# Second attention: scores from a head's own 32 rows, two heads at a time, and value products for four heads at a time

## The chip, the cores and the metric

The kernel runs on one core of a Trainium2 chip. The metric is the time of one execution on the device, in microseconds (us). The engines are TensorE (PE; its weight loads are listed apart as PEld), VectorE (DVE), ScalarE (ACT), GpSimd (POOL) and the queue of SyncE (SP). Each runs its own instructions in order and waits on semaphores.

## The reference, cut to what matters

```python
x = x + window_attention(group_norm(x))      # "A": 16 heads of 32, windows of 64 tokens
t = x.reshape(16, 256, 128)                  # 16 images of 256 tokens
t = t + attention(layer_norm(t))             # "B": 8 heads of 16, each over the image's 256 tokens
t = t + experts(layer_norm(t))               # 8 experts, two for each token

def attention(x):
    q, k, v = split_heads(x @ w_qkv + b_qkv)             # 8 heads of 16 columns
    attn = softmax(einsum('bhqd,bhkd->bhqk', q, k) * 128 ** -0.5)
    return einsum('bhqk,bhkd->bhqd', attn, v) @ w_out + b_out
```

The change is in the second attention, B.

## The kernel before, in words

The work is a software pipeline over the 16 images. An iteration i runs eight stages on eight different images: X and G (normalisation, keys, queries and values of the first attention), A (first attention), M (its output projection, then t1 and the keys, queries and values of the second attention), Bm (second attention), R (its projection), L and K (router). Bm works on image i - 2. Each iteration has eight steps, n = 0 to 7, and each engine has its own list of what it does in each step, with semaphore waits. The order is written out by hand. Step n of Bm is head n.

A head of the second attention goes as follows. TensorE makes its scores in a PSUM bank, pSB for even heads and pSA for odd ones (L1178). VectorE takes the row maximum (L936). ScalarE does the exponential with its sum (L694). VectorE takes the reciprocal (L828) and GpSimd multiplies (L538). TensorE transposes the result into pTB two steps later (L1209) and ScalarE copies it to one of three buffers ptb (L708). When two heads are there, TensorE multiplies them with the values into pOB (L1225). A step also has one key or query chunk of image G on TensorE (L1137 to L1139), which goes to the one bank pG and must be copied out by ScalarE (L606, L611) before the next chunk. ScalarE's eviction of the values v0 (L653) comes in steps 0 and 4.

The scores are exact to float32 because queries and keys are held as a rounded part and a rest. q1 holds, for four heads, 64 rows of rounded queries and 64 rows of rests. The keys are block diagonal: `kbd1` has, for each head, a 128 x 256 block with only this head's rows filled. ScalarE and VectorE write the keys to `kst1` (L636, L927), and eight DMAs on SP's queue (L433) spread the heads to their blocks. Two buffers of `kbd1` are zeroed once by GpSimd (L505). A head's scores are four matmuls over all 128 rows: two halves of the queries by the two parts of the keys.

The first attention makes its scores in steps 0 and 4, for two row groups at a time, in the banks pSA and pTA (L1197), and VectorE adds the bias and moves them to pa (L951). These come behind head 0's and head 4's scores in TensorE's order, and behind their maximum in VectorE's. TensorE's first waits in a step of Bm are:

```python
if n == 0:
    pe.wait_ge(m_qlo, Bm.j + 1)
    pe.wait_ge(k1_dma[Bm.par], Bm.half * 128 + 128)
wait(pe, sb_exp, Bm.j * BU + (n - 1))
```

ScalarE's order in a step that bears on the change is: eviction of the values v0 (steps 0 and 4), exponential of A (odd steps), chunk eviction in odd steps, exponential of head n, chunk eviction in even steps, ptb of head n - 2, pta.

After the attention part the kernel runs the experts, from about 637 us on, which the change does not touch.

Of the kernel before, what the change touches and what calls it, by code (L numbers as in the profile page):

```python
# [6 lines left out]
B, C = 16, 128  # L7
TOK = 256
# [27 lines left out]
PTB_FREE = (-1, 0, -2, 1, 2, 3, 4, 5)  # L36
# [3 lines left out]
C0_DMAS, C1_DMAS, F_DMAS = (2 + NCH) * 16, 8 * 16, 16  # L40
# [39 lines left out]
def head_pair(J, prev, n):  # L80


    return steps_back(J, prev, n, 4) if n % 2 == 0 else []
# [29 lines left out]
def hybrid_kernel(nc, x_tok, x_ch, w0, wo0, bo0, pos, mask, ident_d, gmat_d, sel_d, iota_d,  # L113
# [5 lines left out]
    with ctx:  # L119
# [23 lines left out]
        bk1s = sb("bk1s", [C, 2])  # L143
        bv1s = sb("bv1s", [128, 2])
# [59 lines left out]
        wvl = sa_("wvl", [C, H0 * D0], f32r)  # L204
        w1h = sa_("w1h", [C, W1COLS], f32r)
# [21 lines left out]
        kst1 = sa_("kst1", [128, 2, 2, TOK], f32r)  # L227
        kbd1 = [sa_(f"kbd1_{p}", [128, 2, 2, 4, TOK], f32r) for p in range(2)]
# [11 lines left out]
        ptb = sa_("ptb", [128, 3, 2, TOK])  # L240
# [52 lines left out]
        z_half, z_kv, z_k1 = sem("z_half"), sem2("z_kv"), sem("z_k1")  # L293
# [12 lines left out]
        k1_dma = [sem("k1_dma0"), sem("k1_dma1")]  # L306
# [73 lines left out]
        def _(sp):  # L380
# [20 lines left out]
            sp.dma_start(bq1s[:, :], bq1).then_inc(d_c1, 16)  # L401
            sp.dma_start(bk1s[:, :], bk1).then_inc(d_c1, 16)
# [5 lines left out]
            def iteration(X, G, A, M, Bm, R, L, K):  # L408
# [63 lines left out]
        def _(pool):  # L472
# [13 lines left out]
            def iteration(X, G, A, M, Bm, R, L, K):  # L486
# [17 lines left out]
                if X is not None and X.j in (2, 3):  # L504
                    pool.memset(kbd1[X.par][:, :, :, :, :].bitcast(f32), 0.0).then_inc(z_k1, 1)  # L505
# [85 lines left out]
        def _(a):  # L591
# [8 lines left out]
            def iteration(X, G, A, M, Bm, R, L, K):  # L600
# [13 lines left out]
                for n in range(8):  # L614
# [14 lines left out]
                    if M is not None and n == 6:  # L629
# [3 lines left out]
                        wait(a, k1_dma[(M.par + 1) % 2],  # L633
                             (M.half + M.par) * 128 if M.j > 0 else 0)
                        for g in range(2):
                            last = a.activation(kst1[:, 0, g, :], pM[:, g * TOK:(g + 1) * TOK], ACT.Identity,  # L636
                                                bias=bk1s[:, g:g + 1])
# [20 lines left out]
                    if M is not None and n == 7:  # L658

                        a.wait_ge(m_q, M.j + 1)  # L660
                        if M.j == 0:
                            a.wait_ge(c_bq, 1)
# [825 lines left out]
```

## Time and profile before

| | us |
|---|---|
| median of three runs | 805.01 (804.28 to 808.56) |
| the profiled execution | 800.27 |
| its span | 798.3 |
| PE busy | 649.7 (81%) |
| DVE busy | 546.6 (68%) |
| ACT busy | 506.1 (63%) |
| POOL busy | 473.9 (59%) |
| mean granted TensorE clock | 0.923 of full speed |

Busy time is the union of an engine's instructions. A matmul's listed duration has its drain in it, so two that follow each other overlap in the listing, and the distance of their starts is what each costs in a stream. "Issue" as the end of a wait is one for which the profile shows no releasing instruction.

### The profile page before, as it was taken

The numbers are of one execution on the slowest core, as the hardware profiler recorded it, in microseconds if no ns is written. First come the engines' busy times: TensorE is split into PE (matmuls) and PEld (weight loads), VectorE is DVE, ScalarE is ACT, GpSimd is POOL, SyncE is SP. The second block draws the span as 40 slices with busy tenths as digits, with TensorE's granted clock in tenths as the row PEclk, the third lists the DMA queues.
The fourth block names the chain that finished last, engine by engine and source line by source line (L and its number), as shares of the span: only waits on it lengthen the run. The fifth ranks groups of instructions, "written<-read, shape, count | busy, mean of one in ns | idle before, by whom it ended". The sixth has DMA issues, their size and how long they took to land. (4 is left out here: it accounts for less than half of the span.)

```text
span 798.3 us, 19821 instructions
## 1 busy us (share of the span) xinstructions
PE 649.7 (81%) x6838; PEld 530.3 (66%) x6838; DVE 546.6 (68%) x1593; ACT 506.1 (63%) x1427; POOL 473.9 (59%) x524
## 2 busy tenths in 40 slices
PE   2687988989999998988989989887774099999910
PEld 2566867768777786776777778766553078888810
DVE  5666666768898888878888888895443245565622
ACT  3555868767778777777777787866561056666600
POOL 6354646554857768567676766756544416666645
PEclk9788999989999999999999999999796579999975
DMA  7002112130412304133140421403462113332248
GB/s 215 9 2 35 18 19 55 42 95 8 101 28 82 92 26 101 23 87 65 45 107 10 101 51 60 107 13 91 105 219 87 48 47 86 92 91 83 77 127 218
DMA packets 54217, 59.25 MB, mean 74 GB/s; under 512 B 10370, under 2 KB 49410, under 8 KB 53602
## 3 DMA queue, kind: packets, MB, share of 16 engines
q1 hardware_dynamic: 44918, 45.65, 23.0%
q0 software_dynamic: 4544, 9.38, 3.4%
q10 hardware_dynamic: 4656, 2.95, 1.3%
q8 instruction: 55, 0.90, 0.5%
q14 instruction: 44, 0.36, 0.1%
HBM read 36.00 MB, written 28.64 MB: 81 GB/s over the span
## 5 line engine op out<-in xcount | busy, mean ns | idle before, releaser
L538 POOL TENSOR_TENSOR pb<-pb,rcb 128x512 f32<-128x512 f32 x128 | 151.6, 1184 | 173.7 <-DVE rcb L828 173.1
L583 POOL DMA_INDIRECT ysl<-yo,dst x78 | 74.8, 958 | 61.7 <-DVE yo L1110 45.8
L1209 PE MATMUL pTB<-ident,pb 128*128 128x128 f32 x512 | 81.0, 282 | 13.0 <-ACT ptb L708 10.4
L694 ACT ACTIVATE pb<-pSB,mxb 128x256 f32<-128x256 f32 x128 | 59.6, 470 | 47.2 <-DVE mxb L936 46.6
L546 POOL TENSOR_TENSOR pa<-pa,rca 128x512 f32<-128x512 f32 x64 | 66.9, 1045 | 29.3 <-DVE rca L1001 29.3
L708 ACT ACTIVATE ptb<-pTB 128x512 f32<-128x512 f32 x128 | 77.3, 604 | 6.0 <-PE pTB L1209 4.3
L714 ACT ACTIVATE pta<-pTA 128x512 f32<-128x512 f32 x64 | 38.5, 602 | 65.3 <-PE pTA L1294 65.1
L694 ACT ACTIVATE pb<-pSA,mxb 128x256 f32<-128x256 f32 x128 | 59.9, 480 | 22.5 <-DVE mxb L936 22.4
L572 POOL DMA_INDIRECT slots<-rec,slot x64 | 63.2, 987 | 17.5 <-issue 16.8
L1225 PE MATMUL pOB<-ptb,v 128*32 128x256 f32 x512 | 72.2, 405 | 0.0
L1209 PEld LDWEIGHTS pTB<-ident,pb 128*128 128x128 f32 x512 | 58.8, 143 | 17.9 <-issue 12.8
L1178 PE MATMUL pSB<-kbd,q 128*128 128x256 f32 x256 | 46.5, 305 | 19.7 <-issue 17.9
L936 DVE TENSOR_REDUCE mxb<-pSB 128x2 f32<-128x512 f32 x64 | 43.8, 684 | 26.4 <-PE pSB L1178 26.1
L1084 DVE COPY xs<-pG 128x256 f32<-128x256 f32 x39 | 16.6, 424 | 58.0 <-PE pG L1363 58.0
L1178 PEld LDWEIGHTS pSB<-kbd,q 128*128 128x128 f32 x256 | 36.5, 195 | 28.2 <-issue 25.8
L979 DVE TENSOR_TENSOR pa<-pa,mxa 128x512 f32<-128x512 f32 x64 | 54.8, 856 | 0.3
L936 DVE TENSOR_REDUCE mxb<-pSA 128x2 f32<-128x512 f32 x64 | 43.9, 687 | 11.3 <-PE pSA L1178 9.7
L1269 PE MATMUL pOA<-pta,v 128*64 128x64 f32 x1024 | 45.8, 234 | 7.2 <-ACT t2f L676 6.0
L991 DVE TENSOR_REDUCE sma<-pa 128x8 f32<-128x512 f32 x64 | 43.7, 683 | 10.6 <-ACT pa L684 9.7
L1137 PE MATMUL pG<-xnh,w0h 128*128 128x256 f32 x120 | 41.3, 344 | 11.3 <-POOL xnl L560 5.6
L1269 PEld LDWEIGHTS pOA<-pta,v 128*64 128x64 f32 x1024 | 37.1, 143 | 18.5 <-issue 14.4
L1294 PE MATMUL pTA<-ident,pa 128*128 128x128 f32 x256 | 41.8, 288 | 8.5 <-POOL pa L546 6.9
(214 smaller groups left out, 1977.5 us busy)
## 6 DMA issues: line engine op xcount, KB each, us to landing
slots<-sel_dram SPq DMA_DIRECT2D x16, 1040.0 KB
kbd<-kst SPq DMA_DIRECT2D x128, 64.0 KB
xt<-slots SPq DMA_DIRECT2D x39, 130.0 KB, 2.2
xch<-x_ch_dram SPq DMA_DIRECT2D x4, 512.0 KB, 6.3
xt<-x_tok_dram SPq DMA_DIRECT2D x16, 128.0 KB, 2.9
xch<-t SPq DMA_DIRECT2D x16, 128.0 KB, 2.0
fw<-f_dram SPq DMA_DIRECT2D x1, 2048.0 KB, 9.2
yc<-ysl SPq DMA_DIRECT2D x8, 256.0 KB, 9.3
```

The source lines that it names most:

```text
L538: pool.tensor_tensor(pb[:, b, :, :], pb[:, b, :, :], rcb[:, b, :].unsqueeze(2).to_broadcast([128, 2, TOK]), ALU.mult).then_inc(sb_nrm, 1)
L546: pool.tensor_tensor(pa[:, u, :, :], pa[:, u, :, :], rca[:, b, :].unsqueeze(2).to_broadcast([128, 8, WIN]), ALU.mult).then_inc(sa_nrm, 1)
L572: pool.indirect_dma_start(slots, bass.IndirectOffsetOnAxis(ap=slot[:, K.par, k, s:s + 1], axis=0), rec[:, K.par, s, k, :], None).then_inc( ...
L583: pool.indirect_dma_start(ysl, bass.IndirectOffsetOnAxis(ap=dst[:, t % YB, n:n + 1], axis=0), yo[:, t % YB, n, :], None).then_inc(y_dma[t ...
L694: last = a.activation(pb[:, b, qc, :], (pSB, pSA)[n % 2][:, qc * TOK:(qc + 1) * TOK], ACT.Exp, bias=mxb[:, b, qc:qc + 1], accum_out=smb[:, ...
L708: a.activation(ptb[:, k % 3, :, :], pTB[:, :].rearrange("p (a b) -> p a b", a=2), ACT.Copy).then_inc(tb_ev, 1)
L936: v.tensor_reduce(mxb[:, b1, :], bank[:, :].rearrange("p (a k) -> p a k", a=2), AX.X, ALU.max, negate=True).then_inc(sb_max, 1)
L979: v.tensor_tensor(pa[:, u, :, :], pa[:, u, :, :], mxa[:, b, :].unsqueeze(2).to_broadcast([128, 8, WIN]), ALU.subtract).then_inc(sa_sub, 1)
L1178: mm = pe.matmul((pSB, pSA)[n % 2][:, qc * TOK:(qc + 1) * TOK], q1[:, Bm.par, n // 4, qc * 128:(qc + 1) * 128], kbd1[Bm.par][:, part, n // ...
L1209: mm = pe.transpose(pTB[:, kc * TOK + qc * 128:kc * TOK + (qc + 1) * 128], pb[:, k % PBUFS, qc, kc * 128:(kc + 1) * 128], ident[:, :])
L1225: mm = pe.matmul(pOB[r:r + PAD1, g * TOK:(g + 1) * TOK], v1[:, J.par, kc, h * PAD1:(h + 1) * PAD1], ptb[:, h % 3, kc, :], start=(kc == 0), ...
L1269: mm = pe.matmul(pOA[WIN * jj:WIN * jj + WIN, w * WIN:(w + 1) * WIN], v0[:, J.par, w, jj, u, :, :].rearrange("p a d -> p (a d)"), pta[:, u ...
```

## The change

Each head now has 32 rows of its own: 16 rows of rounded queries and 16 of rests. For this, the weights of queries and keys are copied once into a new order, `w1p`, and the biases are loaded with 16 small DMAs in place of two. The rounded part is made with a scale of 1 or 0 for each row (`is_low`), and VectorE then writes all 128 rows where it wrote the lower 64. Keys are written straight to `k1`, which has two buffers; `kst1`, `kbd1`, their 8 DMAs an image and the memsets are gone. The scores of heads n and n + 1 are issued together in even steps, after the transposes and the chunk, alternating between the two heads' row groups and banks. First-attention scores use pTB in place of pSA, so pTB's transposes wait for VectorE's add, and VectorE does these adds ahead of the head's maximum. There are six buffers ptb in place of three, and value products are issued for four heads together in steps 2 and 6.

```diff
-def head_pair(J, prev, n):
-    return steps_back(J, prev, n, 4) if n % 2 == 0 else []
+def four_heads(J, prev, n):
+    return [(x, k - QUAD + 1) for x, k in steps_back(J, prev, n, 3)] if n % QUAD == 2 else []
...
-            sp.dma_start(bq1s[:, :], bq1).then_inc(d_c1, 16)
-            sp.dma_start(bk1s[:, :], bk1).then_inc(d_c1, 16)
+            for r in range(4):
+                for t in range(2):
+                    rows, of_head = slice(PAD1 * r + D1 * t, PAD1 * r + D1 * t + D1), slice(64 * t + D1 * r, 64 * t + D1 * r + D1)
+                    sp.dma_start(bq1s[rows, :], bq1[of_head, :]).then_inc(d_c1, 16)
+                    sp.dma_start(bk1s[rows, :], bk1[of_head, :]).then_inc(d_c1, 16)
...
-                if M is not None:
-                    wait(sp, m_klo, M.j + 1)
-                    if M.j < 2:
-                        sp.wait_ge(z_k1, M.j + 1)
-                    for h in range(8):
-                        rows = slice(D1 * h, D1 * h + D1)
-                        sp.dma_start(kbd1[M.par][rows, :, :, h % 4, :].bitcast(f32), kst1[rows, :, :, :].bitcast(f32))\
-                          .then_inc(k1_dma[M.par], 16)
...
-                if X is not None and X.j in (2, 3):
-                    pool.memset(kbd1[X.par][:, :, :, :, :].bitcast(f32), 0.0).then_inc(z_k1, 1)
...
                         for g in range(2):
                             last = a.activation(q1[:, M.par, g, :], pM[:, g * TOK:(g + 1) * TOK], ACT.Identity,
-                                                bias=bq1x[:, g:g + 1])
+                                                scale=is_low[:, 0:1], bias=bq1l[:, g:g + 1])
...
-                    a.activation(w1s[:, 0:QK1], w1s[:, 0:QK1], ACT.Copy, scale=SCALE1).then_inc(c_w1s, 1)
+                    for k in range(2):
+                        for t in range(2):
+                            a.activation(w1p[:, k * QK1:(k + 1) * QK1].rearrange("p (g r t d) -> p g r t d", g=2, t=2, d=D1)
+                                         [:, :, :, t, :],
+                                         w1s[:, k * QK1:(k + 1) * QK1].rearrange("p (g t r d) -> p g t r d", g=2, t=2, d=D1)
+                                         [:, :, t, :, :], ACT.Copy, scale=(SCALE1, 1.0)[k])
+                    a.activation(w1p[:, 2 * QK1:], w1s[:, 2 * QK1:], ACT.Copy).then_inc(c_w1s, 1)
...
                 for n in range(8):
-                    if Bm is not None:
-                        if n == 0:
-                            pe.wait_ge(m_qlo, Bm.j + 1)
-                            pe.wait_ge(k1_dma[Bm.par], Bm.half * 128 + 128)
-                        wait(pe, sb_exp, Bm.j * BU + (n - 1))
...
                     if A is not None and n % 4 == 0:
...
-                        if Bm is not None:
-                            wait(pe, sb_exp, Bm.j * BU + n)
+                        for J, k in steps_back(Bm, R, n - 1, 2) if n else (() if R is None else ((R, 5),)):
+                            wait(pe, tb_ev, J.j * BU + k + 1)
                         for pr in range(2):
                             for c in range(NCH):
-                                for r, bank in ((u, pSA), (u + 1, pTA)):
+                                for r, bank in ((u, pTB), (u + 1, pTA)):
...
                     for J, k in steps_back(Bm, R, n, 2):
                         wait(pe, sb_nrm, J.j * BU + (k + 1))
                         wait(pe, tb_ev, J.j * BU + k)
+                        if A is not None and n % 4 == 0:
+                            pe.wait_ge(sa_add, A.j * AU + n // 2 + 1)
...
+                    if Bm is not None and n % 2 == 0:
+                        if n == 0:
+                            pe.wait_ge(m_qlo, Bm.j + 1)
+                        wait(pe, sb_exp, Bm.j * BU + n)
+                        for qc in range(2):
+                            for part in range(2):
+                                for h, bank in ((n, pSB), (n + 1, pSA)):
+                                    r, g = PAD1 * (h % 4), h // 4
+                                    mm = pe.matmul(bank[:, qc * TOK:(qc + 1) * TOK],
+                                                   q1[r:r + PAD1, Bm.par, g, qc * 128:(qc + 1) * 128],
+                                                   k1[r:r + PAD1, Bm.par, part, g, :],
+                                                   start=(part == 0), stop=(part == 1))
+                                    if qc == 1 and part == 1:
+                                        mm.then_inc(sb_mm, 1)
+                    for J, k in four_heads(Bm, R, n):
+                        wait(pe, tb_ev, J.j * BU + (k + QUAD))
...
                         for kc in range(2):
-                            for h in (k, k + 1):
+                            for h in range(k, k + QUAD):
```

## Rows read from the trace of the kernel before

**Rows 1.** The page: span of the profiled execution.

```profile
span 798.3 us, 19821 instructions
```

**Rows 2.** Windows: length, busy PE, PEld, DVE, ACT, POOL, clock, DMA share, GB/s.

```profile
72.30:103.39 31.09, 28.36 (x346) 24.12 (x347) 21.04 (x49) 22.77 (x70) 17.69 (x19) 0.89 0.15 23
103.39:511.66 408.27, 374.43 (x4644) 305.60 (x4645) 338.43 (x919) 310.39 (x945) 265.82 (x293) 0.99 0.24 60
511.66:544.01 32.35, 28.05 (x359) 22.39 (x359) 28.47 (x76) 21.76 (x65) 21.54 (x24) 0.95 0.29 74
241.46:274.55 33.09, 30.91 (x389) 25.35 (x389) 28.82 (x80) 25.87 (x80) 23.27 (x27) 1.00 0.26 65
```

**Rows 3.** Waits of PE, whole span: us in total, times, longest.

```profile
PE pSB L1178 <- issue: 17.9, 15, 3.0
...
PE pSB L1178 <- DMA kbd<-kst: 1.8, 1, 1.8
```

**Rows 4.** Timeline of SP: start, us, what.

```profile
335.10 5.10 SPq L433 DMA_DIRECT2D kbd<-kst  x8
```

**Rows 5.** Timeline of PE, steps 0 to 2 of one image.

```profile
243.19 0.66 PE L1209 MATMUL pTB<-ident,pb 128*128 128x128 f32 x4
243.66 0.36 PE L1137 MATMUL pG<-xnh,w0h 128*128 128x256 f32 x1
...
243.97 0.28 PE L1139 MATMUL pG<-xnl,w0h 128*128 128x256 f32 x1
244.18 1.06 PE L1225 MATMUL pOB<-ptb,v 128*32 128x256 f32 x8
245.20 0.66 PE L1294 MATMUL pTA<-ident,pa 128*128 128x128 f32 x4
245.61 0.72 PE L1178 MATMUL pSA<-kbd,q 128*128 128x256 f32 x4
246.17 0.28 PE L1137 MATMUL pG<-xnh,w0h 128*128 128x256 f32 x1
...
246.53 0.60 PE L1209 MATMUL pTB<-ident,pb 128*128 128x128 f32 x4
...
251.03 2.05 PE L1284 MATMUL pM<-wo0s,o 128*128 128x128 f32 x16
```

**Rows 6.** Timeline of ACT, the same image, steps 7 to 3.

```profile
240.74 0.59 ACT L708 ACTIVATE ptb<-pTB 128x512 f32<-128x512 f32 x1
241.22 0.60 ACT L619 ACTIVATE v<-pM 128x512 f32<-128x512 f32 x1
...
241.96 1.55 ACT L653 ACTIVATE v<-pG 64x256 f32<-64x256 f32 x4
243.54 0.47 ACT L694 ACTIVATE pb<-pSB,mxb 128x256 f32<-128x256 f32 x1
...
244.45 0.38 ACT L606 ACTIVATE k<-pG 128x256 f32<-128x256 f32 x1
244.72 0.60 ACT L708 ACTIVATE ptb<-pTB 128x512 f32<-128x512 f32 x1
...
254.05 0.83 ACT L626 ACTIVATE o<-pOB,bv1s 128x256 f32<-128x256 f32 x2
```

**Rows 7.** Timeline of DVE, the same image, steps 0 and 5.

```profile
243.30 0.69 DVE L951 TENSOR_TENSOR pa<-pSA,bias 128x512 f32<-128x512 f32 x1 [0.40 <-PE pTA L1197]
...
261.53 1.01 DVE L849 CAST ixf<-ix 128x4 f32<-128x4 uint32 x1
```

**Rows 8.** Windows of L1197 alone, step 4: length, busy PE, PEld, clock.

```profile
257.20:258.30 1.10, 1.04 (x64) 0.90 (x64) 1.00 0.00 0
```

**Rows 9.** The filling: SP and ACT timelines, and a window of PE.

```profile
14.37 0.43 SPq L401 DMA_DIRECT2D bq1s<-bq_dram  x1
...
22.26 0.41 ACT L720 ACTIVATE q<-q 128x256 f32<-128x256 f32 x1
...
25.00:47.00 22.00, 15.98 (x151) 0.61 0.00 1
```

More of the change, by code:

```diff
@@ L226, in hybrid_kernel @@
         q1 = sa_("q1", [128, 2, 2, TOK], f32r)
[L227 to L228 removed]
+        k1 = sa_("k1", [128, 2, 2, 2, TOK], f32r)
         v1 = sa_("v1", [128, 2, 2, H1 * PAD1])
@@ L239, in hybrid_kernel @@
         rcb = sa_("rcb", [128, PBUFS, 2])
-        ptb = sa_("ptb", [128, 3, 2, TOK])
+        ptb = sa_("ptb", [128, PTBUFS, 2, TOK])
         attention.close()
@@ L631, in iteration @@
                         a.wait_ge(m_k, M.j + 1)
-                        wait(a, k1_dma[(M.par + 1) % 2],
-                             (M.half + M.par) * 128 if M.j > 0 else 0)
+                        wait(a, sb_mm, (M.j - 1) * BU)
                         for g in range(2):
-                            last = a.activation(kst1[:, 0, g, :], pM[:, g * TOK:(g + 1) * TOK], ACT.Identity,
+                            last = a.activation(k1[:, M.par, 0, g, :], pM[:, g * TOK:(g + 1) * TOK], ACT.Identity,
                                                 bias=bk1s[:, g:g + 1])
@@ L706, in iteration @@
                         wait(a, tb_mm, J.j * BU + (k + 1))
-                        wait(a, ob_mm, J.j * BU + PTB_FREE[k])
-                        a.activation(ptb[:, k % 3, :, :], pTB[:, :].rearrange("p (a b) -> p a b", a=2),
+                        wait(a, ob_mm, J.j * BU + k + 1 - PTBUFS)
+                        a.activation(ptb[:, (J.j * BU + k) % PTBUFS, :, :], pTB[:, :].rearrange("p (a b) -> p a b", a=2),
                                      ACT.Copy).then_inc(tb_ev, 1)
@@ L932, in iteration @@
                         v.wait_ge(m_st, M.j + 1)
+                    if A is not None and n % 4 == 0:
+                        if A.j == 0 and n == 0:
+                            v.wait_ge(c_bias, 1)
+                        for u, bank in ((n // 2, pTB), (n // 2 + 1, pTA)):
+                            v.wait_ge(sa_mm, A.j * AU + (u + 1))
+                            wait(v, ta_mm, (A.j - 1) * AU + (u + 1))
+                            v.tensor_tensor(pa[:, u, :, :].rearrange("p (r c) k -> p r c k", r=2),
+                                            bank[:, :].rearrange("p (r c k) -> p r c k", r=2, c=NCH),
+                                            bias0[:, :, :, :].rearrange("p r x y -> p r (x y)").unsqueeze(2)
+                                            .to_broadcast([128, 2, NCH, WIN]), ALU.add).then_inc(sa_add, 1)
                     if Bm is not None:
@@ L943, in iteration @@
                         v.tensor_scalar(rs1[:, :], mv1[:, :, 1], EPS, None, ALU.add).then_inc(m_eps, 1)
-                    if A is not None and n % 4 == 0:
-                        if A.j == 0 and n == 0:
-                            v.wait_ge(c_bias, 1)
-                        for u, bank in ((n // 2, pSA), (n // 2 + 1, pTA)):
-                            v.wait_ge(sa_mm, A.j * AU + (u + 1))
-                            wait(v, ta_mm, (A.j - 1) * AU + (u + 1))
-                            v.tensor_tensor(pa[:, u, :, :].rearrange("p (r c) k -> p r c k", r=2),
-                                            bank[:, :].rearrange("p (r c k) -> p r c k", r=2, c=NCH),
-                                            bias0[:, :, :, :].rearrange("p r x y -> p r (x y)").unsqueeze(2)
-                                            .to_broadcast([128, 2, NCH, WIN]), ALU.add).then_inc(sa_add, 1)
                     if M is not None and n == 4:
@@ L1206, in iteration @@
                         wait(pe, tb_ev, J.j * BU + k)
+                        if A is not None and n % 4 == 0:
+                            pe.wait_ge(sa_add, A.j * AU + n // 2 + 1)
                         for kc in range(2):
```

44 lines of the change are left out of this document (21 added, 23 removed).

## The prediction

> **What bounds the kernel now.** I read the page's span line first, then windows cut at the first second-attention score of each image, then TensorE's waits, then one image piece by piece on every engine. The span is 798.3 us [rows 1]. The 16 images of the second attention start from 72.30 on: 31.09 us to the next, then twelve images in 408.27 us (34.02 each), then 32.35 us [rows 2]. TensorE is busy 374.43 of the 408.27 us, and in the cleanest image 30.91 of 33.09 us; VectorE has 28.82 there, ScalarE 25.87 [rows 2]. So TensorE sets the period, but VectorE and ScalarE run in order and have only 4 to 7 us an image to lose. TensorE's largest wait is at the first score of an image: 17.9 us in 15 waits put down to "issue", and 1.8 us to the DMA that makes the block-diagonal keys [rows 3]. That DMA is what all of them wait for: its eight issues take SP 5.10 us, to 340.20 [rows 4], the scores start some 3 us later, and m_qlo, the other wait, had been met at the value projection.
>
> **The change, TensorE's work.** A head's scores are four matmuls, issued at 245.61 and left at 246.17: 0.56 us [rows 5]. They become eight for two heads, alternating between row groups and banks. The trace has no such pair. Lower bound: both row groups stream together, 4 x 0.12 = 0.48 us (0.12 is the spacing within L1137 to L1139: 246.17 to 246.53 for three [rows 5]). Upper bound: one after the other, 8 x 0.12 = 0.96. The nearest row is L1197: 64 records on two row groups and two banks in 1.04 us [rows 8], 0.017 us each, which only overlap gives, for weight loads too. I take 0.48, and 0.10 us on either side for a change of tile shape (from the last 0.12 us slot after 243.97, 244.09, to 244.18 for L1225 [rows 5]). A pair then costs 0.68 against 1.12: 1.8 us less an image. The Trainium skill, "TensorE: Matmul & The Clock Gate", section "LDWEIGHTS", speaks against this: a load's time goes by its columns, not its rows, so the eight loads cost what eight full ones do. By its figure (128 columns / 1.2) that is 0.85 us a pair if they queue; no load of that shape is in this trace to settle it.
>
> Value products: two heads take 244.18 to 245.20, 1.0 us with both shape changes [rows 5]; eight records overlap by two. With four column groups I take the same 1.05 us for four heads (lower bound), against 2.0 (upper: two and two as now). L1197's four tiles at a time are the nearest row. That saves 1.9 us an image. Together TensorE loses 3.7 us of work an image, and the wait for the keys goes, 17.9 / 15 = 1.2 us on average [rows 3], 0.65 in the cleanest image.
>
> **The change, order.** This is where I expect it to be lost. Three new dependences: (1) The scores of heads n and n+1 are issued together and need both banks, so exp n-1; before, one bank ran a step ahead. (2) First-attention scores go to pTB, so at steps 0 and 4 they wait for the ptb eviction of head 5 or 1, the last thing ScalarE does in the step before; the transposes behind them wait for VectorE's bias add, with nothing in TensorE's queue between. (3) At steps 0 and 4 the pair stands behind these scores, the transposes and the keys, and VectorE does its adds ahead of the head's maximum. Queued behind each wait on TensorE are the keys, whose eviction ScalarE does only after the exp, and for which the next step's keys wait. So exp to exp becomes one ring through PE, DVE and ACT.
>
> Pieces, from start to start of the next unless said: exp 0.90 (243.54 to 244.45, two activations), seen at 1.04; key eviction 0.27; ptb 0.48, seen at 0.60; pta and the exp of A, as wide as ptb, 0.50 and 0.54; v0 eviction 1.58; o1 0.71, its 0.83 less the overlap [rows 6]; add 0.69, seen by TensorE at 0.75, the maximum of a head as long, 0.73 with the hand-over [rows 7]; on TensorE transposes 0.45, keys 0.52, A-scores 1.05 and seen at 1.20, end of a pair seen 0.20 after its last slot [rows 5, 8]. From exp to exp of the heads:
> 0 to 1: exp, keys, ptb, pta, A's exp, keys, back to back on ScalarE: 2.9.
> 1 to 2: exp and ptb seen 1.50, transposes 0.45, keys 0.52, pair 0.10 + 0.48 + 0.20, maximum 0.73: 4.0.
> 2 to 3: from the pair's end four-head product 1.05, output projection 1.9 (2.05 with its drain [rows 5]), transposes 0.60 seen; pta then starts 2.7 after exp 2; pta 0.50, o1 0.71, A's exp 0.54, keys 0.27: 4.7.
> 3 to 4: exp, the copy xnh (0.3, estimated like a key eviction), ptb seen: 1.85; A-scores 1.20, add 0.75, transposes 0.45, keys 0.52, pair 0.78, maximum 0.73: 6.3.
> 4 to 5: VectorE leads: exp seen 1.04, reciprocal 0.1, subtract 0.6, the cast held up by GpSimd 1.01 [rows 7], two small ones 0.5, maximum 0.73: 3.9.
> 5 to 6: t1l 0.4 after maximum 5, the six matmuls of k and the A-values 1.5, transposes, keys, pair, maximum 2.5: 4.4.
> 6 to 7: four-head product and six q matmuls 1.9 behind the pair, transposes seen 1.7 after exp 6, pta 0.50, q's two roundings 0.86 and 0.85 (as the two of o1 [rows 6], on either engine), maximum 0.7: 4.6.
> 7 to 0: as 3 to 4 without xnh: 5.9; the v0 eviction (1.58) hides in it.
> Sum 36.7 us an image, against 34.0 now. TensorE would be busy 27.2 of it.
>
> **The sum.** First image, without the stages behind (cast 0.9, o1 0.7, the like hold-up at step 6, 1.1): 36.7 - 2.7 = 34.0, +2.9. Twelve at 36.7 - 34.0: +32.2. The last with first-attention scores has no key chunks (3 x 0.5 in the ring), and the exp after it no A-scores (1.20 + 0.75 + 0.5): 32.8, +0.4. At 72.30 the key wait of 1.8 [rows 3] goes but A-scores come ahead: exp 0 is 1.20 + 0.75 + 0.45 + 0.52 + 0.78 + 0.73 = 4.4 behind their start, where it was 0.75 + 0.73 = 1.5 behind its own scores: 4.4 - 1.5 - 1.8 = +1.1. Filling: SP issues 16 small bias DMAs where there were 2 (0.43 us each and 0.04 between [rows 9]), 14 x 0.47 = 6.6 us more before the group is full. ScalarE waits for the whole group at 22.26 [rows 9] and nothing else covers it; the issues would end near 23.3, landing 2 us on, so it loses 3.1 us, and the four scattered weight copies and the extra pass add 1.1; with VectorE's small ones +4.5. The removed memsets of GpSimd hide beside a first attention that waits for VectorE: nothing. End: the longest key wait, 3.0 us [rows 3], at the last image, goes, but the pair stands behind transposes, 0.45: -2.6. Two images have no first attention: a pair takes 0.90 + 0.48 to its second exp and 0.90 + 0.60 + 0.45 + 0.78 + 0.73 to the next, 4.9 us, 19.7 an image; I estimate 3 us less than now for the first, and 1 for the last, where GpSimd's slot writes hold the last head back as now. Sum: 2.9 + 32.2 + 0.4 + 1.1 + 4.5 - 6.6 = +34.5. The profiled execution took 800.3 us (span 798.3 and 2.0 around it), the median of the runs is 805.0; so 834.8 in its terms, and 805.0 + 34.5, some 839, as a median.
>
> **Rivals.**
> A, TensorE stays the bound and the rest hides (faster). For it: it is busy 30.91 of 33.09 [rows 2]. Then 33.09 - 3.7 - 0.65 = 28.7, which VectorE's 28.82 of work [rows 2] with a few gaps makes some 30.5: 14 x -3.5 = -49, with the ends -2: about 755. Against it: the ring above has no slack that I see. It decides if the A-scores don't hold up the pair, that is if ring pieces 3 to 4 and 7 to 0 come out 3 us shorter each. Chance 0.10.
> B, the ring closes near the present period: contention between VectorE and GpSimd falls otherwise (the cast alone has 0.9 us of it [rows 7]), and two or three more pieces overlap. At 33 us 14 x -1, with the ends -2: 789; at 34, 803. Chance 0.08 for clearly faster, 0.09 for within 0.5%.
> C, pairs and fours don't run side by side. Four pairs in the ring get 0.48 each, +1.9 us an image, the fours mostly beside: 14 x 1.9, 866. Chance 0.12. The rule on loads in the Trainium skill, "TensorE: Matmul & The Clock Gate", section "LDWEIGHTS", would by its figure end near there, 860 (0.37 more for each of 56 pairs), if loads of two row groups queue.
> D, the ring as forecast, but TensorE, idle a quarter of the time, is given less clock. In the filling its mean clock was 0.61, with 15.98 of 22 us busy [rows 9]; in steady images 1.00 [rows 2]. A tenth of the time at the lower level, 1.2 GHz, doubles some 14 us of ring pieces for a tenth: +1.4 an image, 859. My longest new waits are 2 us. Chance 0.06.
>
> **Numbers.** Forecast 0.55; A 0.10, B 0.17, C 0.12, D 0.06. Slower: 0.55 + 0.12 + 0.06 = 0.73; 0.5%, 4 us, is about what a measurement of this kernel can tell from no change. Same 0.09, faster 0.18. The ring's own error I put at 2 us an image (one hold-up of 1.0 us gained or lost at two places), 28 us, so 811 to 867 for the likeliest case; for all of them 790 to 868 leaves out A, part of B and the tail of C, 0.18.
>
> **What would show it.** Right: in steady images the first scores 36 to 37 us apart; TensorE busy near 27 us; TensorE waiting for VectorE's add of pTB about 0.8 us twice an image, and for ScalarE's key and ptb evictions; ScalarE waiting 1.5 us or more for the maximum at heads 0, 2, 4, 6; no key wait; a pair of heads' scores in 0.6 us; four heads' values in 1.1 us; everything 4 to 5 us late at the first add. Wrong: a period under 34, or scores of a pair that take 1 us. What would make it wrong most easily is a ring piece that in truth runs beside another.

## The result

| | median of the runs, us | against before |
|---|---|---|
| before | 804.64 (796.84 to 808.56, 10 runs) | |
| after | 905.88 (899.58 to 912.65, 10 runs) | 1.127 (1.122 to 1.133) |

The change makes the kernel 12.7% slower. The forecast was 839, with a range of 790 to 868: the direction was right, the size was not. The profiled execution of after took 914.7 us, 8.8 above its median, and that of before 800.3, 4.4 below its own, so what is read from the two profiles below adds up to 114.6 us, where the medians are 101.2 apart.

The page of the kernel after; the last row is the granted TensorE clock in 40 slices:

```profile
span 912.9 us, 19650 instructions
PE 701.9 (77%) x6838; PEld 573.0 (63%) x6838; DVE 528.9 (58%) x1595; ACT 504.4 (55%) x1431; POOL 463.7 (51%) x522
PEclk9578967676877888887978878897775558999985
```

TensorE has less to do and is busy longer: 701.9 us against 649.7. The mean clock is 0.790 where it was 0.923. The windows below are cut at the first pair of scores of an image, with the columns of [rows 2]; the first three answer to its first three, the last is one image:

```profile
79.41:113.89 34.48, 26.62 (x353) 21.26 (x352) 21.06 (x50) 23.76 (x73) 18.56 (x20) 0.94 0.02 6
113.89:614.10 500.21, 415.91 (x4642) 339.98 (x4641) 325.81 (x919) 309.13 (x946) 265.14 (x294) 0.80 0.11 39
614.10:650.99 36.89, 28.63 (x297) 22.70 (x296) 26.21 (x77) 20.76 (x62) 18.82 (x22) 0.79 0.10 37
367.57:408.74 41.17, 33.59 (x389) 27.40 (x388) 28.16 (x79) 25.78 (x79) 23.39 (x27) 0.83 0.11 41
```

The twelve steady images take 500.21 us, 41.7 each, against 408.27, 34.0 each [rows 2]. In the single image VectorE and ScalarE have the work they had (28.16 and 25.78), and TensorE is idle 7.6 of 41.17 us. Its clock is 0.83: a third of the image runs at the lower level, 1.2 GHz. Over the twelve images the clock is 0.80, two fifths at the lower level, where before had 0.99 [rows 2]. The span is 114.6 us longer. The difference falls into these parts (each is a difference of window ends, so the sum is 0.1 off by rounding):

| part | forecast | measured |
|---|---|---|
| start of the first second-attention scores | 5.6 | 79.41 - 72.30 = 7.1 |
| first image | 2.9 | 34.48 - 31.09 = 3.4 |
| twelve images | 32.2 | 500.21 - 408.27 = 91.9 |
| last image with first-attention scores | 0.4 | 36.89 - 32.35 = 4.5 |
| the rest, to the end of the span | -6.6 | 261.9 - 254.3 = 7.6 |
| sum | 34.5 | 114.5 |

TensorE's waits in the kernel after, whole span, as in [rows 3] (us in total, times, longest):

```profile
PE pG L1140 <- ACT k L598: 26.0, 26, 1.5
PE pTB L1199 <- DVE pa L937: 23.5, 26, 1.2
PE pTB L1185 <- ACT ptb L699: 19.3, 27, 2.0
PE pTB L1199 <- ACT ptb L699: 16.0, 16, 2.9
PE pOA L1274 <- ACT t2f L667: 12.8, 13, 1.0
```

The key wait is gone. In its place stand the waits that the prediction named: the keys (L1140) for ScalarE's eviction, the transposes (L1199) for VectorE's add, the first-attention scores (L1185) for the ptb eviction. Each is 0.7 to 1 us on average.

TensorE's timeline around two pairs of scores and two four-head products, the first of each at 2.4 GHz and the second at 1.2 GHz:

```profile
367.57 0.38 PE L1213 MATMUL pSB<-k,q 32*128 32x256 f32 x1
367.57 0.38 PE L1213 MATMUL pSA<-k,q 32*128 32x256 f32 x1
367.79 0.28 PE L1213 MATMUL pSB<-k,q 32*128 32x256 f32 x1
...
375.33 0.58 PE L1213 MATMUL pSB<-k,q 32*128 32x256 f32 x1
375.33 0.58 PE L1213 MATMUL pSA<-k,q 32*128 32x256 f32 x1
375.71 0.41 PE L1213 MATMUL pSB<-k,q 32*128 32x256 f32 x1
...
357.45 1.07 PE L1230 MATMUL pOB<-ptb,v 128*32 128x256 f32 x16
...
376.48 1.93 PE L1230 MATMUL pOB<-ptb,v 128*32 128x256 f32 x16
```

The matmuls of the two heads start together, so a pair does run side by side. Four heads' products take 1.00 us to the next start (357.45 to 358.45), the time that two heads' took [rows 5]. Rival C is out. What is left to explain is the clock and the order, and how much each is worth.

### The profile page after: what moved, and what is told of

It reads as the page before. It is cut to its first block and busy times, and to the rows that moved or that the text cites. A ratio compares the mean times of both kernels' runs of the same rounds, so it can differ in the third digit from the quotient of the medians.

```text
span 912.9 us, 19650 instructions
## 1 busy us (share of the span) xinstructions
PE 701.9 (77%) x6838; PEld 573.0 (63%) x6838; DVE 528.9 (58%) x1595; ACT 504.4 (55%) x1431; POOL 463.7 (51%) x522
## 5 line engine op out<-in xcount | busy, mean ns | idle before, releaser
L1199 PE MATMUL pTB<-ident,pb 128*128 128x128 f32 x512 | 101.8, 334 | 44.8 <-DVE pa L937 23.5
L1199 PEld LDWEIGHTS pTB<-ident,pb 128*128 128x128 f32 x512 | 72.1, 172 | 55.5 <-issue 47.5
L575 POOL DMA_INDIRECT ysl<-yo,dst x78 | 74.6, 957 | 59.7 <-DVE yo L1113 44.4
L1140 PE MATMUL pG<-xnh,w0h 128*128 128x256 f32 x120 | 52.7, 439 | 26.5 <-ACT k L598 16.6
L1213 PE MATMUL pSB<-k,q 32*128 32x256 f32 x256 | 64.8, 388 | 0.0
L1213 PE MATMUL pSA<-k,q 32*128 32x256 f32 x256 | 64.8, 389 | 0.0
L1213 PEld LDWEIGHTS pSB<-k,q 32*128 32x128 f32 x256 | 48.5, 260 | 12.9 <-issue 9.5
L1185 PEld LDWEIGHTS pTB<-k,q 32*64 32x64 f32 x1024 | 35.5, 141 | 32.5 <-issue 32.5
L1299 PE MATMUL pTA<-ident,pa 128*128 128x128 f32 x256 | 49.1, 325 | 8.5 <-POOL pa L538 7.5
L1185 PE MATMUL pTB<-k,q 32*64 32x64 f32 x1024 | 39.6, 229 | 19.3 <-ACT ptb L699 19.3
L937 DVE TENSOR_TENSOR pa<-pTB,bias 128x512 f32<-128x512 f32 x32 | 22.1, 691 | 50.2 <-PE pTA L1185 50.2
```

The lines of the kernel that those rows point to most:

```text
L575: pool.indirect_dma_start(ysl, bass.IndirectOffsetOnAxis(ap=dst[:, t % YB, n:n + 1], axis=0), yo[:, t % YB, n, :], None).then_inc(y_dma[t ...
L1140: pe.matmul(out_, wh, xh, start=True, stop=False)
L1185: mm = pe.matmul(bank[WIN * w:WIN * w + WIN, (pr * NCH + c) * WIN:(pr * NCH + c + 1) * WIN], q0[D0 * r:D0 * r + D0, A.par, c, t:t + WIN], ...
L1199: mm = pe.transpose(pTB[:, kc * TOK + qc * 128:kc * TOK + (qc + 1) * 128], pb[:, k % PBUFS, qc, kc * 128:(kc + 1) * 128], ident[:, :])
L1213: mm = pe.matmul(bank[:, qc * TOK:(qc + 1) * TOK], q1[r:r + PAD1, Bm.par, g, qc * 128:(qc + 1) * 128], k1[r:r + PAD1, Bm.par, part, g, :], ...
```

## Experiments

In several kernels TensorE gets matmuls whose result nobody reads, written to a half of pM once its last reader is done (a wait for that is added ahead of most of them); at full clock one costs about 0.12 us:

```python
def keep_busy(count):
    if Bm is not None and A is not None:
        for _ in range(count):
            pe.matmul(pM[:, TOK:2 * TOK], wvh[:, 0:128], w0h[:, 0:TOK], start=True, stop=True)
```

All kernels compute the whole reference. "Clock" is the mean granted clock of the whole profiled execution, "period" the time of a typical steady image in it. Each ratio is to the runs of before made beside the experiment.

| | kernel | median, us | ratio to before (95%) | clock | period, us |
|---|---|---|---|---|---|
| | after | 905.9 | 1.127 (1.122 to 1.133) | 0.790 | 41.2 |
| 1 | after, TensorE kept busy in its waits | 861.9 | 1.079 (1.071 to 1.086) | 0.900 | 37.3 |
| 2 | pair of scores at the head of the step | 809.2 | 1.014 (1.009 to 1.019) | 0.879 | 34.2 |
| 3 | 32-row scores one head at a time, order of before | 849.4 | 1.066 (1.059 to 1.072) | 0.840 | 38.1 |
| 4 | after, value products by twos | 899.4 | 1.128 (1.119 to 1.137) | 0.851 | 41.0 |
| 5 | 3 with value products by twos | 802.1 | 1.004 (1.002 to 1.007) | 0.923 | 33.9 |
| 6 | 3 with 8 unread matmuls in one wait | 801.1 | 1.001 (0.998 to 1.005) | 0.905 | 33.6 |
| 7 | before with value products for four heads | 791.1 | 0.989 (0.984 to 0.995) | 0.907 | 31.9 to 35.5 |
| 8 | 2 with 8 unread matmuls in two waits | 795.6 | 0.994 (0.990 to 0.998) | 0.909 | 33.1 |
| 9 | after, small bias loads late | 907.8 | 1.135 (1.130 to 1.140) | 0.791 | 41.0 |
| 10 | 8 with 10 unread matmuls and late bias loads | 788.8 | 0.987 (0.983 to 0.990) | 0.906 | 33.2 |
| 11 | pair behind the A-scores, ahead of the transposes | 817.7 | 1.024 (1.018 to 1.030) | 0.887 | 34.9 to 36.4 |
| 12 | 3 with 8 unread matmuls where there is no wait | 844.3 | 1.058 (1.050 to 1.065) | 0.856 | 34.5 and 39.0 |

### 1. The clock alone: TensorE kept busy in its waits

```python
# behind the A-scores, steps 0 and 4: keep_busy(6); step 1, ahead of the keys: keep_busy(8)
# step 3, ahead of the values of the first attention: keep_busy(5)
```

> The changed kernel with filler work added on TensorE, 128x256 matmuls of constant weights into the unused half of pM: 6 behind the first-attention scores of steps 0 and 4 (where TensorE waits for VectorE's add), 8 ahead of step 1's keys, 5 ahead of step 3's values, 25 an image (3.0 us at full clock); its results are overwritten. Theory 1 (the ring of waits through PE, DVE and ACT is 36.7 us an image at full clock, and TensorE's idle time brings the clock down to half in a third of each image, which adds the other 4.3): with more to do the granted clock of the steady images rises from 0.83 to 0.95 or more, and the image falls from 41 to 37 to 38 us, some 850 us in all. Rival (the ring itself is 41 us and the clock costs nothing, since TensorE waits anyway): still 41 us an image or more, 905 us or slower.

TensorE gets 25 matmuls more an image, and the kernel is 44 us faster (39 us by the two ratios: before took 804.6 us beside after and 799.3 beside this experiment). The image and the clock are as theory 1 had them, the time is 12 us above its 850. Windows of the twelve steady images and of one of them:

```profile
112.28:561.71 449.43, 385.69 (x4943) 315.82 (x4943) 329.81 (x919) 309.80 (x946) 264.63 (x294) 0.98 0.12 43
...
262.70:299.90 37.20, 31.74 (x415) 25.97 (x414) 28.13 (x80) 25.76 (x79) 23.06 (x27) 1.00 0.13 45
```

So the clock costs 500.21 - 449.43 = 50.8 us of the twelve images, 4.2 each, in the profiled executions; by the medians it is 39 to 44 us of the whole. The image at full clock also judges the forecast ring, for no piece of it is stretched. ScalarE's timeline, the first exponential of each head, 0 to 7 and 0 again:

```profile
262.67 0.48 ACT L685 ACTIVATE pb<-pSB,mxb 128x256 f32<-128x256 f32 x1 [2.68 <-DVE mxb L944]
...
265.59 0.51 ACT L685 ACTIVATE pb<-pSA,mxb 128x256 f32<-128x256 f32 x1
...
269.69 0.47 ACT L685 ACTIVATE pb<-pSB,mxb 128x256 f32<-128x256 f32 x1 [2.28 <-DVE mxb L944]
...
274.38 0.49 ACT L685 ACTIVATE pb<-pSA,mxb 128x256 f32<-128x256 f32 x1
...
280.79 0.47 ACT L685 ACTIVATE pb<-pSB,mxb 128x256 f32<-128x256 f32 x1 [2.90 <-DVE mxb L944]
...
284.54 0.47 ACT L685 ACTIVATE pb<-pSA,mxb 128x256 f32<-128x256 f32 x1 [0.33 <-DVE mxb L944]
...
288.85 0.47 ACT L685 ACTIVATE pb<-pSB,mxb 128x256 f32<-128x256 f32 x1 [1.80 <-DVE mxb L944]
...
293.57 0.47 ACT L685 ACTIVATE pb<-pSA,mxb 128x256 f32<-128x256 f32 x1 [0.47 <-DVE mxb L944]
...
299.94 0.48 ACT L685 ACTIVATE pb<-pSB,mxb 128x256 f32<-128x256 f32 x1 [2.69 <-DVE mxb L944]
```

The same rows of the kernel after, heads 1 to 4 of the image from 367.57:

```profile
371.98 0.51 ACT L685 ACTIVATE pb<-pSA,mxb 128x256 f32<-128x256 f32 x1
...
377.31 0.47 ACT L685 ACTIVATE pb<-pSB,mxb 128x256 f32<-128x256 f32 x1 [3.51 <-DVE mxb L944]
...
383.46 0.49 ACT L685 ACTIVATE pb<-pSA,mxb 128x256 f32<-128x256 f32 x1
...
391.10 0.47 ACT L685 ACTIVATE pb<-pSB,mxb 128x256 f32<-128x256 f32 x1 [4.14 <-DVE mxb L944]
```

| leg | 0-1 | 1-2 | 2-3 | 3-4 | 4-5 | 5-6 | 6-7 | 7-0 | sum |
|---|---|---|---|---|---|---|---|---|---|
| forecast | 2.9 | 4.0 | 4.7 | 6.3 | 3.9 | 4.4 | 4.6 | 5.9 | 36.7 |
| experiment 1 | 2.9 | 4.1 | 4.7 | 6.4 | 3.8 | 4.3 | 4.7 | 6.4 | 37.3 |
| after | 2.9 | 5.3 | 6.2 | 7.6 | 3.8 | 4.3 | 4.7 | 6.4 | 41.2 |

Seven of the eight legs are within 0.15 us of the forecast. The kernel after adds 1.2 to 1.5 us in three legs; its clock is at 1.2 GHz in a part of each.

### 2 and 11. The order alone: where the pair stands

Experiment 2 moves the pair (L1213) ahead of the A-scores (L1185) and VectorE's two adds (L937) back behind the maximum:

```diff
+                    if Bm is not None and n % 2 == 0:     # PE: the pair, first in the step
...
                     if A is not None and n % 4 == 0:      # then the A-scores, keys, transposes
...
-                    if A is not None and n % 4 == 0:      # DVE: the adds, from ahead of the maximum
...
+                    if A is not None and n % 4 == 0:      # to behind it
```

> The changed kernel with the pair's scores moved back to the head of each even step, ahead of the first-attention scores, and VectorE's adds back behind the head's maximum; pairs, 32-row keys, fours and the use of pTB stay. Theory 1: pieces 7 to 0 and 3 to 4 of the ring lose the first-attention scores, the add, the transposes and the keys (3.3 us each), of which ScalarE's own work and the keys behind take back some 1.3: 33 to 34 us an image at full clock, TensorE 27 us busy in it, clock over 0.9; some 805 us, 790 to 825. Rival (what costs is that both banks are filled together, so no head is ahead): over 38 us an image, 870 us or more.

The time is 809.2, 1.4% above before. The twelve steady images are back at the time of before, 408.27 us [rows 2]; their window:

```profile
102.60:510.18 407.58, 348.94 (x4644) 291.60 (x4645) 329.58 (x919) 314.12 (x947) 266.59 (x293) 0.95 0.13 47
```

The A-scores are still in pTB, two heads still wait for both banks. So of the three dependences that the prediction listed, the first two cost little. The third, the place of the pair in its step and of the adds on VectorE, is nearly the whole of the loss, with the clock that it took along (0.95 here, 0.80 in after). Experiment 11 splits it (with unread matmuls as in experiment 8, so that the clock is comparable):

```diff
                     if A is not None and n % 4 == 0:      # A-scores
+                    if Bm is not None and n % 2 == 0:     # the pair
+                        keep_busy(8)                      # steps 0 and 4
                     # keys, transposes, keys
-                    if Bm is not None and n % 2 == 0:
```

> The kernel after with one thing of its order changed: the pair of scores stands behind the A-scores but ahead of the transposes and keys (VectorE's adds stay ahead of the maximum), with 8 unread matmuls behind the pair in steps 0 and 4. It shares the clock's state with the pair-first kernel with 8 unread matmuls (33.1 us an image, 795.6) and tells which half of the order costs: by the ring, legs 1 to 2 and 5 to 6 lose the transposes and keys (0.45 + 0.52 each), legs 3 to 4 and 7 to 0 the add, transposes and keys (0.75 + 0.45 + 0.52, less what VectorE's second add then takes, 0.6): 2 x 0.97 + 2 x 1.1 = 4.1 of the 37.3 us an image measured with the clock held, so 33.2 and 800 to 806. Rival (the A-scores ahead of the pair and the adds ahead of the maximum are most of it): 35 us or more an image, 825 to 840.

It gave 817.7, between the two expectations: 12 us above the first, where falls of the clock were left (clock 0.91 to 0.95 in its images, periods of 34.9 and 36.4), so that its split is a rough one. Its unread matmuls stand behind the pair, and there are 16 an image where experiment 1 has 25. Against experiments 1 (861.9) and 8 (795.6), the pair behind the transposes and keys costs 44 us, and behind the A-scores and adds another 22.

### 3, 5, 6 and 12. The falling clock: one wait of 1.15 us

Experiment 3 takes the scores of one head at a time from 32 rows, in before's order and banks; so that of the change the 32-row keys without their DMA, and the four-head products, remain. Against before:

```diff
                                 mm = pe.matmul((pSB, pSA)[n % 2][:, qc * TOK:(qc + 1) * TOK],
-                                               q1[:, Bm.par, n // 4, qc * 128:(qc + 1) * 128],
-                                               kbd1[Bm.par][:, part, n // 4, n % 4, :],
+                                               q1[r:r + PAD1, Bm.par, g, qc * 128:(qc + 1) * 128],
+                                               k1[r:r + PAD1, Bm.par, part, g, :],
```

> The changed kernel with one head's scores at a time at the head of each step in turns of banks, first-attention scores in pSA and VectorE's adds behind the maximum, all as before the change; 32-row keys without DMA, six ptb and four-head products stay. Theory 1: the order was the loss, so this is 33 us an image or less: the key wait (1.2 us) and 1.9 us of value products go, eight changes of tile shape come (0.1 to 0.2 us each): 785 to 805 us. Rival (32-row scores or fours themselves lose): 830 us or more.

The time, 849.4, is on the rival's side. Windows of the kernel: one steady image, a stretch of it ahead of a fall of the clock, and the stretch after; then TensorE's timeline in the former:

```profile
321.60:359.70 38.10, 35.53 (x388) 28.39 (x388) 27.91 (x80) 26.36 (x79) 23.25 (x27) 0.87 0.13 44
320.70:324.10 3.40, 1.99 (x24) 1.34 (x15) 2.87 (x5) 2.64 (x9) 3.38 (x4) 1.00 0.09 31
324.10:334.30 10.20, 10.20 (x63) 8.00 (x62) 4.87 (x13) 5.11 (x15) 6.71 (x10) 0.50 0.01 2
```

```profile
321.73 0.36 PE L1140 MATMUL pG<-xnh,w0h 128*128 128x256 f32 x1 [0.26 <-ACT v L644]
...
323.47 0.66 PE L1297 MATMUL pTA<-ident,pa 128*128 128x128 f32 x4 [1.15 <-POOL pa L538]
```

The transposes of the first attention wait 1.15 us for GpSimd, 0.26 us stood before that, and from 324.1 on TensorE runs 10.2 us at 1.2 GHz, without a pause. It is the same in the last nine of the twelve steady images: the wait is 1.15 to 1.37 us, the clock falls between its end (or just before it) and 1.4 us later, and stays low for 10.2 us, in three of them 13.7. The first three have no such wait and no fall; one of them:

```profile
141.30:173.10 31.80, 30.45 (x384) 24.47 (x384) 26.19 (x73) 25.94 (x79) 18.46 (x20) 1.00 0.12 44
```

Experiments 5, 6 and 12 are three ways to deal with that wait.

Experiment 5 sets `QUAD = 2`: value products by twos, as before.

> The third kernel (scores of one head at a time from 32 rows, before's order, no key DMA) with the value products by twos instead of fours: what is left of the change against before is the 32-row keys alone. Theory 1 (a wait of TensorE in a stretch of small tiles is what brings its clock down, and the clock is what the third kernel loses): the added 1.9 us of work an image lands partly in the wait for GpSimd's A-probabilities (1.15 us an image), so the time stays within 15 us of 849 or falls somewhat with a clock above 0.84. Theory 2 (the four-head products on four column groups themselves take the clock): mean clock back above 0.90 and a time below 825. Theory 3 (clock has no part, TensorE is simply the bound): 849 + 14 x 1.9 = 875 or more.

Experiment 6 puts 8 unread matmuls into the wait, and experiment 12 puts the same 8 into step 3, where TensorE has none:

```diff
+                    if n == 0 and Bm is not None and A is not None:   # experiment 6, ahead of L1297
+                        keep_busy(8)
```

```diff
+                        if n == 3 and Bm is not None and A is not None:   # experiment 12
+                            keep_busy(8)
```

> The third kernel with 8 matmuls of 128x256 that nobody reads (0.9 us at full clock) put into the one wait of an image after which its clock fell each time: step 0, ahead of the A-transposes that wait for GpSimd (1.15 us). Its images took 31 to 32.5 us while the clock stayed at 2.4 GHz, and 38.1 once 10.2 us of each were at 1.2 GHz. Theory 1 (that wait takes the clock): the falls are gone, images near 31.5 to 32.5, mean clock over 0.90, time 849 - 12 x 6 = about 775, in any case below 800, so faster than before although TensorE does more work. Rival (work on a quarter of the rows takes the clock, waits or not): falls stay, 849 + 14 x 0.5, 845 to 860.

> A control for the sixth kernel: again the third kernel (849 us, falls of the clock in every steady image) with 8 unread matmuls of 128x256 an image, but in step 3, where TensorE has no wait, instead of in the one wait behind the A-scores of step 0 (which gave 801 us and no falls). Theory 1 (it is the wait at that place that takes the clock): the falls stay, clock 0.82 to 0.87, and TensorE has 0.9 us more to do: 850 to 866. Rival (more activity of full tiles anywhere in the image is what holds the clock): falls gone, clock over 0.90, 795 to 815.

TensorE's timeline ahead of the same transposes in experiments 5, 6 and 12, and windows of one image of 6 and two of 12:

```profile
346.66 1.06 PE L1228 MATMUL pOB<-ptb,v 128*32 128x256 f32 x8
347.89 0.66 PE L1297 MATMUL pTA<-ident,pa 128*128 128x128 f32 x4 [0.17 <-POOL pa L538]
```

```profile
306.09 1.11 PE L1173 MATMUL pM<-w0h,wvh 128*128 128x256 f32 x8
307.39 0.66 PE L1305 MATMUL pTA<-ident,pa 128*128 128x128 f32 x4 [0.19 <-POOL pa L538]
```

```profile
397.20 0.66 PE L1302 MATMUL pTA<-ident,pa 128*128 128x128 f32 x4 [1.15 <-POOL pa L538]
```

```profile
305.50:339.10 33.60, 31.93 (x396) 25.91 (x396) 27.84 (x80) 26.24 (x81) 23.29 (x27) 1.00 0.14 50
```

```profile
319.22:358.25 39.03, 36.16 (x397) 29.35 (x396) 27.93 (x80) 26.66 (x80) 23.29 (x26) 0.87 0.12 43
358.25:392.73 34.48, 31.65 (x398) 25.88 (x397) 27.79 (x80) 26.48 (x80) 23.26 (x26) 1.00 0.13 48
```

With 8 matmuls in the wait the falls are gone from the steady images and the kernel is 48 us faster. The same 8 elsewhere leave the wait at 1.15 us, and two images of three still lose 4.5 us each (39.03 against 34.48). The time, 844.3, is far from the rival's 795 to 815, but also below the 850 to 866 of theory 1, because the third image of three has the same wait and keeps its clock. So in these images the fall needs this wait, but the wait is not enough by itself. Nor is the length of a wait all: over eight images of experiment 6 (238 to 507 us) TensorE waits 1 us for VectorE's `t1l` in each, with no fall.

```profile
PE pM L1140 <- DVE t1l L982: 8.2, 8, 1.3
```

What makes the difference (the small tiles around the wait, or where the wait falls in time) no run separates. Experiment 5 shows what had covered the wait: a product for two heads, 1.06 us, stands in step 0. With products for four heads step 0 has none, TensorE waits in its place, and the clock falls. The part of the change that saves TensorE 1.9 us an image cost, in this order, 4.2 us in such an image (38.1 against 33.9). My theory in experiment 5 had foreseen a time near 849; its second one, a time below 825 and a clock above 0.90, is what came, though the way there is the uncovered wait, not the four column groups: experiment 6 has them at full clock. In experiment 6 I had expected 775, in any case under 800, and images of 31.5 to 32.5. It gave 801.1 and 33.6: TensorE is busy 31.93 of 33.60 us there, so its own work is the bound again, near the period of before.

### 4 and 7. The four-head products

Experiment 4 is the kernel after with `QUAD = 2`; experiment 7 is the kernel before with the four-head products and six ptb buffers, one part of the change alone.

> The changed kernel with value products for two heads at a time as before the change (six buffers kept). Theory 1: 1 us more TensorE work in ring pieces 2 to 3 and 6 to 7, but also less idle: 41 to 43 us an image, 905 to 930 us, and the clock no lower than 0.83. Rival (fours are what makes TensorE idle and the clock fall): the clock rises over 0.9 and the time falls under 890 us.

> The kernel before with one part of the change alone: value products for four heads at once (six ptb buffers), all else as before. My price for that part was 1.9 us of TensorE an image. Theory 1 (before is bound by TensorE, the part does what its price says, clock kept by 128-row scores): 16 x 1.5 less, 775 to 788. Rival 2 (the time freed turns into the wait for the key DMA or for VectorE): 792 to 802. Rival 3 (the part itself costs clock: less work, more wait): over 805 with a mean clock under 0.90.

Experiment 4 has 1.9 us more work an image, a higher clock (0.851) and, within the intervals, the time of after: in the ring of after the saving is worth nothing. At 899.4 it lies between the two expectations (905 to 930, and under 890). Experiment 7 is 1.1% faster than before, 791.1 us where theory 1 had 775 to 788. Rival 2 (792 to 802) is nearer: in an image at full clock TensorE is busy 28.7 of 32.9 us, and 1 us of waiting for the key DMA and 1.4 for VectorE's `t1l` fill what was freed.

### 8, 9 and 10. The filling, and a version that beats both

Experiment 8 adds `keep_busy(8)` behind the A-scores of experiment 2, where the transposes wait for the add.

> The second kernel (pairs of scores at the head of the step, adds behind the maximum, 809 us, mean clock 0.88, one stretch of 3.4 us at 1.2 GHz an image) with 8 unread matmuls of 128x256 behind the A-scores in steps 0 and 4, where the transposes wait 1 us for VectorE's add. Theory 1 (this wait takes the clock): no falls in the steady images, period 34.2 - 1.5 to 34.2 - 2, time 780 to 790. Rival (the period is set by the ring, whose pieces run at full clock anyway): falls may go, but the time stays at 800 to 812.

Neither as it stands: most falls are gone, but four steady images keep one, the period is 33.1 us where theory 1 had 32.2 to 32.7, and the time, 795.6, is between theory and rival. It is 14 us less than experiment 2. Experiment 9 issues the small bias loads last, with a semaphore of their own that is waited for where the first keys are rounded; the two small operations that scale the query biases move there too.

```diff
-                    sp.dma_start(bq1s[rows, :], bq1[of_head, :]).then_inc(d_c1, 16)     # 16 of these, ahead of bv1s
+                    sp.dma_start(bq1s[rows, :], bq1[of_head, :]).then_inc(d_bias, 16)   # behind rbs
+                        if M.j == 0:
+                            a.wait_ge(d_bias, 16 * 16)
```

> The kernel after, with the 16 small bias loads issued behind the other constants and waited for only where the first keys are rounded (on a semaphore of their own). It isolates the filling term of the prediction (+4.5 us; in the kernel after, the first add of the first attention starts at 30.29 us against 25.35 before). Theory (the loads delay the group that ScalarE waits for): first add back to 25.4 to 26.5, time 905.9 - 4 = 898 to 904. Rival (the four scattered weight copies and the extra pass are the delay): first add stays at 29 or later and the time at 904 to 910. No theory expects this to change the period of an image.

SP's and ScalarE's timelines of the kernel after, the row of its first adds (last two times: first and last start), and that of before:

```profile
15.06 0.44 SPq L406 DMA_DIRECT2D bq1s<-bq_dram  x1
...
22.14 0.42 SPq L407 DMA_DIRECT2D bk1s<-bk_dram  x1
```

```profile
26.27 0.91 ACT L713 ACTIVATE w1p<-q 128x128 f32<-128x128 f32 x4 [3.70 <-DMA rbs<-rb_dram]
```

```profile
L937 DVE TENSOR_TENSOR pa<-pTB,bias x1: 692/692/692, 30.3 to 30.3; 128x512 f32<-128x512 f32 x1
```

```profile
L951 DVE TENSOR_TENSOR pa<-pSA,bias x2: 690/691/692, 25.4 to 37.3; 128x512 f32<-128x512 f32 x2
```

ScalarE's row in experiment 9:

```profile
22.58 0.91 ACT L717 ACTIVATE w1p<-q 128x128 f32<-128x128 f32 x4
```

The loads hold ScalarE for 26.27 - 22.58 = 3.7 us, and the first add of experiment 9 is at 26.8: of the 4.9 us lost in the filling 3.5 are the loads and 1.4 the copies. That split is rough: in the ten kernels with the loads early the first add lies between 29.5 and 33.1 us, in the two with them late at 26.8, and in before and experiment 7 at 25.4 and 26.8. The first exponential of the second attention comes 5.0 us earlier than in after (75.9 against 80.9), the last 3.9 (707.6 against 711.4). The median doesn't show it, it is 1.9 us above after, where the theory had 898 to 904. So the term is there and its mechanism holds; that it comes out at the end isn't shown.

> What the runs so far point to: the change with pairs of scores at the head of the step (809), 10 unread matmuls in the wait for VectorE's add at steps 0 and 4 (8 of them gave 795.6, with falls of the clock left in four images), and the late bias loads. Theory (the three losses of the change are separate and add up): 795.6 - 4.5 for the filling - up to 3 for the remaining falls = 786 to 792, ratio 0.982 to 0.991. Rival (filling hides, or more unread work pushes the pair of the next step): 793 to 798.

788.8, as the theory had it: 1.3% faster than before, 2.7% faster than experiment 2, which has neither the unread matmuls nor the late loads (ratios 0.987 and 1.014). Experiment 7, before with the four-head products alone, gives 1.1% with far less. Between the two this isn't separated.

## Why the prediction was wrong

**Right: what bounds and which way.** The order, not TensorE's work, sets the time; the three largest waits came at the places named, and the key wait went. TensorE's pieces were right: a pair costs 0.48 us and a shape change of 0.10 (the last of its four starts is at 368.03, 0.46 after the first, and takes 0.12), four heads' products 1.00. The Trainium skill, "TensorE: Matmul & The Clock Gate", section "LDWEIGHTS", says that a load's time goes by its columns and not its rows. The trace agrees (in the image before, the loads of a pair are listed with 0.18 us, those of 128 rows with 0.19), but the estimate from its figure, 0.85 us for eight loads that queue, didn't come: the loads of the two heads start together. One sign wasn't met: TensorE was to be busy near 27 us, and has 31.74 us in the image of experiment 1, less 3.0 for the unread matmuls 28.7. What the other 1.5 are, no run shows.

**Right: the ring.** At full clock it is 37.3 us where 36.7 was forecast. The one leg that is off is 7 to 0, 6.4 for 5.9. Together with the few falls that experiment 1 has left, the order costs 449.43 - 408.27 = 41.2 us of the twelve images, against the 32.2 of the sum. The kernel whose legs are compared has the unread matmuls in it; a ring at full clock without them was not run.

**Wrong, and most of the miss: "in steady images 1.00", rival D.** The sum was made at full clock, and D was given a tenth of the time at 1.2 GHz, +1.4 us an image, and a chance of 0.06. Measured are a third to two fifths of the time and 4.2 us an image, 50.8 us over twelve. D's way to a price was sound: a third of 14 us of ring pieces is 4.7. What failed is the step that sized it, "my longest new waits are 2 us": it counts on waits of up to 2 us bringing the clock down for a tenth of the time only. In experiment 3 falls follow a wait of 1.15 us, and they go when that wait is filled (experiments 6 and 12). The prediction held the numbers for more: TensorE busy 27.2 of 36.7 us, so idle 9.5 us an image, and in the filling 15.98 of 22 us at a clock of 0.61 [rows 9]. With D's own formula and a third of the time, 839 would have become 839 + 14 x 4.7 = 905. That this is the measured time is luck: 66 us for the clock is more than its 50.8, and the ring, the start and the ends, 29 us of the miss in the profile, are not in it.

**Right in kind, a little small: the filling.** +4.5 forecast, 4.9 measured at the first add. The first pair's exponential then comes 2.2 us later still, where 1.1 was forecast.

**Wrong: the ends.** The last image with first-attention scores was to cost 0.4 and costs 4.5; the rest was to be 6.6 shorter and is 7.6 longer. With the clock held in the steady part (experiment 1) these are 35.64 - 32.35 = 3.3 and 261.4 - 254.3 = 7.1, and even with the pair first (experiment 10) the rest takes 256.6. So the 6.6 us, of which 2.6 came from rows and 4 were estimated and not built from legs, are not there in the kernels with after's order or with the pair first. The clock may have a part in it: in the rest it is 0.76 in after and 0.83 in before and in experiment 5, where the rest is 251.9 us, 2.4 shorter than before. How large that part is no run separates.

The miss in the profile, 114.5 - 34.5 = 80.0 us, adds up: 59.7 from the twelve images, of which 50.8 are the clock and 9.0 the ring, and 20.3 from the start, the first image and the ends. In the medians the miss is 905.9 - 839 = 67.

## What to carry to other kernels

Work taken from TensorE is only a gain while something else stands in its place: list what each removed or moved piece had covered, and where waits of 1 us are uncovered, price a good part of the image at 1.2 GHz (here a quarter to two fifths), or hold the clock with unread matmuls and measure both. When an order makes a ring through three engines, work it out leg by leg (it came out within 2%), then ask at which clock each leg runs. And put what the other engines wait for first in its step: moving one group of eight matmuls to the head of its step, and two additions behind a maximum, took the loss from 12.7% to 1.4%.

## What was not expected of the hardware

- In experiment 3 one wait of 1.15 us an image is followed by 10.2 us at 1.2 GHz, though TensorE is busy all of these 10.2 us. It took 48 us of 849, and 8 unread matmuls in the wait took it back. The wait of 1 us for `t1l` in each image of experiment 6 had no such effect.
- Unread matmuls in waits cost less than they bring here: 25 of them an image, 3 us of work, made the kernel 44 us faster.
- 32-row scores of one head at a time cost what 128-row scores cost, 0.73 us listed against 0.72 [rows 5]; alone they bring nothing (experiment 5, 1.004), though the key wait is gone and the filling is longer; two heads side by side take the time of one.
